# Row dots of the key layer: one multiply and one reduction, or eight multiply-and-sum instructions

**Profile.** The page is one execution under the profiler, slowest core; times in us unless marked ns, Lnnn a source line. Parts: engine busy times, 40 slices in busy tenths (PEclk is TensorE's granted clock), DMA queues, the critical chain, the costliest instruction groups (busy, mean ns, idle before and its releaser), DMA issues. The chain is left out here.

```text
span 4210.7 us, 41712 instructions
## 1 busy us (share of the span) xinstructions
PE 3518.8 (84%) x11808; PEld 1627.7 (39%) x11808; DVE 2593.5 (62%) x4568; ACT 1462.9 (35%) x2139; POOL 2417.1 (57%) x1758
## 2 busy tenths in 40 slices
PE   7999999999999999997632887787788778778877
PEld 2232332323233232323311554444444444445544
DVE  3857758485866858565575666665666666566521
ACT  3433434343434434342310242333424232342412
POOL 5647566574757556463267657565665766567410
PEclk9999999999999999998855998988989898898989
DMA  2011010101001010002386435353332534234311
GB/s 96 21 31 25 16 41 15 41 21 31 20 16 41 15 41 21 20 21 74 111 167 88 82 64 98 71 99 60 77 88 63 96 71 101 56 71 96 63 52 47
DMA packets 140463, 245.11 MB, mean 58 GB/s; under 512 B 32208, under 2 KB 88720, under 8 KB 137872
## 3 DMA queue, kind: packets, MB, share of 16 engines
q0 software_dynamic: 41216, 96.54, 15.2%
q1 hardware_dynamic: 98880, 145.78, 11.5%
q10 hardware_dynamic: 144, 0.00, 0.0%
HBM read 165.79 MB, written 42.86 MB: 50 GB/s over the span
## 5 line engine op out<-in xcount | busy, mean ns | idle before, releaser
L1313 POOL DMA_INDIRECT s_rows<-hidden_table,s_expert_at x1024 | 1076.1, 1051 | 678.5 <-issue 661.1
L496 DVE TENSOR_SCALAR s_probs<-ps_scores 128x1024 f32<-128x1024 f32 x512 | 616.2, 1212 | 428.4 <-PE ps_scores L615 378.8
L375 ACT ACTIVATE s_probs<-s_probs 128x1024 f32<-128x1024 f32 x512 | 541.4, 1057 | 881.9 <-DVE s_probs L496 880.1
L615 PE MATMUL ps_scores<-s_query,s_krope 64*128 64x512 f32 x2048 | 589.7, 654 | 46.5 <-DVE s_probs L496 36.7
L629 PE MATMUL ps_av<-s_probs,s_v 128*64 128x512 f32 x2048 | 554.9, 623 | 1.8 <-DVE s_oT L485 1.0
L280 POOL TENSOR_TENSOR s_pool_prob_sum<-s_pool_prob_sum,s_probs 128x1024 f32<-128x1024 f32 x192 | 453.3, 2361 | 66.3 <-ACT s_probs L375 51.4
L1762 DVE TENSOR_TENSOR s_logits<-s_logits,s_ps_b 128x512 f32<-128x512 f32 x152 | 104.5, 687 | 487.5 <-PE s_ps_b L1977 292.6
L259 POOL TENSOR_TENSOR s_krope<-s_kraw,s_cosT 128x1024 f32<-128x1024 f32 x64 | 150.5, 2351 | 411.4 <-ACT s_kraw L354 411.4
L615 PEld LDWEIGHTS ps_scores<-s_query,s_krope 64*128 64x128 f32 x2048 | 158.0, 188 | 469.3 <-issue 289.5
L1977 PE MATMUL s_ps_a<-s_w_in,s_ctxT_or_tiles 128*128 x480 | 256.1, 661 | 42.7 <-issue 31.9
L478 DVE RECIPROCAL s_recip<-s_recip 128x128 f32<-128x128 f32 x256 | 238.4, 939 | 62.6 <-ACT s_recip L352 62.6
(11 more groups left out here) (204 smaller groups left out, 5307.1 us busy)
## 6 DMA issues: line engine op xcount, KB each, us to landing
s_kswap<-s_kraw SPq DMA_DIRECT2D x256, 128.0 KB, 2.3
s_rows<-hidden_table,s_expert_at POOLq DMA_INDIRECT x1024, 3.6
s_mask_or_rows<-in_maskT SPq DMA_DIRECT2D x64, 256.0 KB, 3.6
s_mask_or_rows<-expert_slots SPq DMA_DIRECT2D x120, 128.0 KB, 2.4
expert_results<-s_mask_or_rows SPq DMA_DIRECT2D x120, 128.0 KB, 2.1
s_context<-in_ctx POOLq DMA_DIRECT2D x8, 1024.0 KB, 5.4
s_ctxT_or_tiles<-in_ctxT SPq DMA_DIRECT2D x8, 1024.0 KB, 9.5
s_x_in<-in_x POOLq DMA_DIRECT2D x8, 512.0 KB, 4.6
```

What stands on the lines that cost most here:

```text
L375: nc.scalar.activation(p, p, ACT.Exp, scale=SCALE).then_inc(exp_done, 1)
L496: nc.vector.tensor_scalar(probs[:, i % PROB_SLOTS, :], ps_s[i % SCORE_SLOTS][:], CLIP / SCALE, -CLIP / SCALE, ALU.min, ALU.max).then_inc(c ...
L615: ins = nc.tensor.matmul(ps_s[i % SCORE_SLOTS][:, a * SEQ:(a + 1) * SEQ], krope[head, t % K_SLOTS, kt * P:(kt + 1) * P], query[head, t % 2 ...
L1313: nc.gpsimd.indirect_dma_start(out=rows[:, slot, k, :], out_offset=None, in_=d["table"], in_offset=bass.IndirectOffsetOnAxis(ap=expert_at[ ...
```

**Old kernel.**

| | before |
|---|---|
| median of 3 runs | 4211.53 us |
| profiled execution, its own time | 4212.31 us |
| profiled execution, span | 4210.7 us |
| TensorE busy | 3518.8 us (84%) |
| VectorE busy | 2593.5 us (62%) |
| ScalarE busy | 1462.9 us (35%) |
| GpSimd busy | 2417.1 us (57%) |
| VectorE busy, 2080 to 2330 us | 169.26 of 250 us |
| VectorE busy, 3035 to 3270 us | 142.09 of 235 us |
| TensorE busy, 2080 to 2330 us | 80.05 of 250 us |
| TensorE busy, 3035 to 3270 us | 192.80 of 235 us |

**Reference program.**

```python
H_all = _gelu(latents @ W1)
x_proj = jnp.einsum('nd,fd->nf', xf, W2[:, :D])
hg = H_all[eidx]                                        # n rows, 4 heads, 8 picks, 128 numbers
act = _gelu(jnp.einsum('nhkf,nf->nhk', hg, x_proj)) * probs
acc = jnp.einsum('nhk,nhkf->nf', act, hg)
out = acc @ Wv / NUM_HEADS
```

**Modification.** In `dot`, the multiply over 128 x 1024 elements and the reduction to 128 x 8 are replaced by eight instructions that each multiply 128 elements of a gathered row by the projection and write their sum to one column of `dots`; the products still go to `prod`. The semaphore step between the two old instructions is gone, so `weigh` counts one step fewer.

```diff
-            CHOICE_STEPS, ROUTE_A, ROUTE_B, WEIGH = 11, 4, 9, 5
+            CHOICE_STEPS, ROUTE_A, ROUTE_B, WEIGH = 11, 4, 9, 4
...
-                slot, done = ROW_SLOT[u], (UNITS2 * kb + u) * WEIGH
+                slot = ROW_SLOT[u]
...
-                nc.vector.tensor_tensor(prod[:].rearrange("p (k f) -> p k f", f=D_HIDDEN), rows[:, slot],
-                                        proj[:, u // KEY_HEADS % 2, :].unsqueeze(1).to_broadcast([P, TOP, D_HIDDEN]),
-                                        ALU.mult).then_inc(weighed, 1)
-                dve.wait_ge(weighed, done + 1)
-                nc.vector.tensor_reduce(dots[:, u % 2, :], prod[:].rearrange("p (k f) -> p k f", f=D_HIDDEN), AX.X,
-                                        ALU.add).then_inc(dotted, 1)
+                for k in range(TOP):
+                    ins = nc.vector.tensor_tensor_reduce(
+                        prod[:, k * D_HIDDEN:(k + 1) * D_HIDDEN], rows[:, slot, k, :], proj[:, u // KEY_HEADS % 2, :],
+                        1.0, 0.0, ALU.mult, ALU.add, dots[:, u % 2, k:k + 1])
+                ins.then_inc(dotted, 1)
```

More of the change, by code:

```diff
@@ L1652, in weigh @@
                 nc.vector.tensor_tensor(dots[:, n, :], acts[:, n, :], prob[:, u, :], ALU.mult).then_inc(weighed, 1)
-                dve.wait_ge(weighed, done + 2)
+                dve.wait_ge(weighed, done + 1)
                 nc.vector.tensor_tensor(r, r, dots[:, n, :].unsqueeze(2).to_broadcast([P, TOP, D_HIDDEN]),
                                         ALU.mult).then_inc(weighed, 1)
+                dve.wait_ge(weighed, done + 2)
+                nc.vector.tensor_tensor(r[:, 0:4], r[:, 0:4], r[:, 4:8], ALU.add).then_inc(weighed, 1)
                 dve.wait_ge(weighed, done + 3)
-                nc.vector.tensor_tensor(r[:, 0:4], r[:, 0:4], r[:, 4:8], ALU.add).then_inc(weighed, 1)
-                dve.wait_ge(weighed, done + 4)
                 nc.vector.tensor_tensor(r[:, 0:2], r[:, 0:2], r[:, 2:4], ALU.add).then_inc(weighed, 1)
@@ L1661, in weigh @@
                     wait_made(dve, o, b, ("accT", u // KEY_HEADS - 1))
-                dve.wait_ge(weighed, done + 5)
+                dve.wait_ge(weighed, done + 4)
                 nc.vector.tensor_tensor(acc[:, u % KEY_HEADS, :], r[:, 0, :], r[:, 1, :], ALU.add).then_inc(used, 1)
```

**Predicted.** Prediction: in the second half VectorE leads the opening and TensorE the batches; 37 exposed dots at 0.15 us less each give about 6 us less, so 4206 us, between 4185 and 4232 us.

**Outcome.** Change in run time: -1.0%.

| | before | after |
|---|---|---|
| median | 4213.0 us (4209.15 to 4215.8, 4 runs) | 4168.74 us (4167.8 to 4171.55, 4 runs) |
| profiled execution, own time | 4212.31 us | 4167.8 us |
| profiled execution, span | 4210.7 us | 4166.2 us |
| VectorE busy, from 2080 us to the end | 1224.46 us | 1139.91 us |
| TensorE busy, from 2080 us to the end | 1569.73 us | 1559.30 us |

The ratio is 0.9897 with a 95% interval of 0.988 to 0.9914: 44 us, or 1.0%, faster. The granted clock is the share of TensorE's full speed that it was given.

What follows compares the result with a forecast made beforehand.

Steps and rivals of the forecast that it cites:

- The price of one new instruction: In each dot, eight instructions at 284 ns, then 202 ns per further one, plus some 75 ns per written sum: 2.3 us.
- 37 places: Dots assumed exposed: three in each of seven batches plus 16 in the opening, 0.15 us each, about 6 us less.
- The places on the path: In the batches, three dots in each of seven count, before the update of x; most of the saving is off the path.
- one pair of TensorE's starts: In the tile steps TensorE starts its products every 6.44 us while VectorE waits, so shorter dots gain nothing there.
- The opening: Opening stretch of the second half, led by VectorE: all 16 units' dots on the path, 0.15 us less each.
- The route: Before the update of x, the weighing at 2585.75 us waits for the dot's GELU; the update starts when weighing ends.
- The way to the other side: In each dot, sum read-outs wait for multiplies to drain: 0.44 us each, dot 3.5 us, kernel about 4230 us.

**Why the prediction was wrong.**

The prediction was 4206 us, between 4185 and 4232 us: faster, with the gain at 6 us. The kernel took 4168.74 us, 44 us less than the 4213.0 us before it. The main cause is the length of a dot: 1.78 us against 2.5 us, in batches where ScalarE's GELU waits for it and, behind that, the hidden products (VectorE's product of a SiLU and another matrix product in the second layer's experts). With a spare reduction that put the signal back to 2.48 us, and all else as in the new kernel, it took 4211.6 us, a ratio to before of 0.9986, so all but 6 us of the gain was gone. (A ratio here is to the kernel before as it was timed with that run, 4216 to 4218 us, and the us that go with it are worked out from it.)

1. **The price of one new instruction was too high.** The prediction took 202 ns for each further one, from four row maxima in a row, and added 75 ns for writing out each sum. The 202 ns held: a new multiply starts every 211 ns. The 75 ns did not. The read-out is an instruction of its own, 81 ns long, and it runs beside the next multiply, which starts at the same moment (both at 2580.40 us). So a dot lost 0.70 us and not 0.15 us (2.48 less the 2.3 of the prediction is 0.18). This was the larger failure: the prediction's own 37 places at 0.70 us would have given 26 us, near 4186 us, at the lower edge of the range.

2. **The places on the path were miscounted in the batches.** The prediction took three dots in each of seven batches, and none in the tile steps. The gain of 44 us is worth 44 / 0.70 = 63 full dots, nine in each batch. The step that failed was to take one pair of TensorE's starts, 6.44 us apart, for the whole tile stage. Those starts are still 6.44 us apart. But the 14 steps between the hidden products of a batch's tiles took 7.9 us each on average before (777.0 us over seven batches), and in the fourth batch six of the nine that hold a dot fell by 0.64 to 0.69 us, two of them from 7.71 to 7.07 and from 8.57 to 7.88 us. With the new dots in the tile stage and at the end of the batch alone the kernel took 4192.34 us (ratio 0.9936, 27 us less), with those ahead of the tiles alone 4199.43 us (0.9951, 21 us less).

3. **The opening was counted as exposed, and it is not.** The prediction gave it 16 of the 37 places. VectorE did save its time there, but it then waited: ScalarE stood 13.04 us for a load of queries that lies behind the expert weights in its queue, and the GELU of a dot stood behind that. With the new dots in the opening alone the kernel took 4226.26 us, a ratio of 1.0015 (1.0006 to 1.0024): slightly slower, for a reason that stays open. Before, VectorE already waited 29.3 us in the opening for gathered rows, in eight waits, a sign that transfers set the pace.

4. **The route was right in part.** The prediction named the wait of the weighing for the GELU, ahead of the update of x. It did not name what stands behind the GELU in the tile steps: the shorter dot lets ScalarE run GELU, table load (1.28 us) and SiLU earlier, and the hidden product waits for the SiLU. In the second batch it came 3.97 us after the dot's first instruction instead of 4.66 us. With a spare reduction behind the dot, so that VectorE was held as long as before, the kernel took 4211.6 us when the dot was signalled after it and 4184.64 us when it was signalled ahead of it (ratios 0.9986 and 0.9918): ScalarE's earlier start alone is worth 0.68%, about 29 us.

5. **The way to the other side didn't happen.** It had each sum wait until its multiply has drained, 0.44 us for one of the eight. The measured step is 0.211 us.

Two smaller things remain. Some 6 us stayed when the dot was as long as before (0.9986, interval up to 0.9998). In that trace GpSimd's gathers ran in 995 ns on average, against 1,051 ns before, and VectorE waited 7.6 us for GpSimd's step of the norm, against 23.1 and 17.8 us in two traces of the kernel before. That may be the reason; it was not tested.

And the clock took part of the gain back. In the tile stage of the fourth batch six steps became 0.64 to 0.69 us shorter, but the stage only 1.9 us, since two others became 1.0 us longer and one 0.4 us. The ninth step holds a dot too, yet it went from 9.02 to 10.04 us: TensorE's four products there took 3.50 us instead of 1.88, at a granted clock of 0.53 (the lower level, 1.2 GHz, for nearly all of it) instead of 1.00. Timeline, before and after:

```profile
3219.67 1.88 PE L1977 MATMUL s_ps_a<-s_w_in,s_ctxT_or_tiles 128*128 x4
...
3196.46 3.50 PE L1976 MATMUL s_ps_a<-s_w_in,s_ctxT_or_tiles 128*128 x4
```

The whole stage, busy times by stretch (us, busy of each engine with counts, then granted clock, DMA share, GB/s), before and after:

```profile
3153.50:3266.60 113.10, 93.29 (x326) 55.07 (x325) 69.69 (x158) 52.61 (x89) 58.13 (x54) 0.95 0.28 63
...
3132.90:3244.10 111.20, 94.72 (x320) 55.34 (x318) 63.85 (x285) 53.13 (x89) 54.38 (x54) 0.92 0.30 64
```

The ninth step took 10.0 us in five of the seven batches after the change; in the sixth, where the clock held, it fell from 9.02 to 8.37 us, the full gain of a dot. Why the clock falls there isn't shown: just ahead of it TensorE waits for the sum of weighed rows in both kernels, 2.64 us before and 1.91 us after in the fourth batch. The two parts of the change, 27 and 21 us, add up to the 44 us within their intervals all the same, so this is a side effect and not the cause.

**What to carry to other kernels.**

Price a chain of short instructions by the distance between their starts, not by their listed length: eight listed at 287 ns, with eight read-outs of 81 ns, took 1.78 us together, and replaced two that took 2.5 us. To find what a dot of one engine is worth, follow it to the engine that waits for it (here the GELU, then a table load, then the SiLU), and look at every step of the stage, since a pair that keeps TensorE's pace says nothing about the others. A stretch in which the engines wait for transfers may give nothing back for faster arithmetic: here the opening, with VectorE busy 169 of 250 us, gave nothing.

**What the runs showed of the hardware that was not expected.**

- A multiply with a sum is two instructions of VectorE, 1,024 rows of 287 ns and 1,024 of 81 ns, and the second runs beside the next multiply, so that starts stand 0.211 us apart. The Trainium skill (VectorE: DVE Perf Modes, "Two Vector instructions with no wait between them") says that an operation that also writes out its accumulator is two instructions, the main one and an accumulator read; this trace agrees. The rules at the end of the same page say to minimise the number of operations and not to fuse for performance; here 16 short instructions were 0.70 us faster than two long ones, and the measurement decides.
- GpSimd's gathers issue faster beside the new instructions. Worked out from the start and length of the rows in the batches: a gather that overlaps no work of VectorE took 0.95 us on average (211 before), one that overlaps the old multiply 1.25 us (132 before), one that overlaps the new instructions 0.97 us (165 after). A gather can overlap several instructions, so this is a hint, not a price. The Trainium skill (SBUF — State Buffer, "Who interferes with whom") says that a multiply of two SBUF tensors contends with GpSimd's reads; the mean beside the old multiply points the same way. The new one reads two SBUF tensors as well and shows next to nothing (0.97 against 0.95 us).
